# A linear-attention layer: half of each head's weighted sum on GpSimd, and the sums later in the vector engine's turn

## What was changed

GpSimd adds elements 4 to 7 of each group of 8 products to elements 0 to 3, for the numerators, in place, one token tile at a time. The vector engine sums the denominators' groups of 8 in one instruction, and the four that are left of each numerator in one instruction for each tile. The sums and the division stand at the end of the vector engine's turn, behind the norm of i+3, the features of i+2 and the add of i-1; the last add follows the loop. Two semaphores are added.

```diff
+            def pool_fold(pool, i):
+                for part in range(TT):
+                    pool.wait_ge(s["s_prod"], 5 * i + 2 * part + 2)
+                    both = self.prod[:, part, 0:LD, :].rearrange("p v (h e) -> p (v h) e", e=LD)
+                    pool.tensor_tensor(both[:, :, 0:LD // 2], both[:, :, 0:LD // 2], both[:, :, LD // 2:LD], ALU.add) \
+                        .then_inc(s["s_fold"], 1)
...
-                for i in range(B):
-                    f.pool_rstd(pool, i)
+                for i in range(-3, B):
+                    if i + 3 < B:
+                        f.pool_rstd(pool, i + 3)
+                    if 0 <= i:
+                        pool_fold(pool, i)
...
-                wait(dve, s["s_red"], i)
+                wait(dve, s["s_red"], 2 * i)
+                wait(dve, s["s_den"], i)
...
-                dve.tensor_reduce(self.red[:, :, :, :].rearrange("p t v h -> p (t v h)"),
-                                  self.prod[:, :, :, :].rearrange("p t v (h e) -> p (t v h) e", e=LD),
-                                  mybir.AxisListType.X, ALU.add).then_inc(s["s_red"], 1)
-                dve.wait_ge(s["s_red"], i + 1)
+                dve.tensor_reduce(self.red[:, :, LD, :], self.prod[:, :, LD, :].rearrange("p t (h e) -> p t h e", e=LD),
+                                  mybir.AxisListType.X, ALU.add).then_inc(s["s_den"], 1)
+                for t in range(TT):
+                    dve.wait_ge(s["s_fold"], 2 * i + t + 1)
+                    dve.tensor_reduce(self.red[:, t, 0:LD, :].rearrange("p v h -> p (v h)"),
+                                      self.prod[:, t, 0:LD, :].rearrange("p v (h e) -> p (v h) e", e=LD)
+                                      [:, :, 0:LD // 2], mybir.AxisListType.X, ALU.add).then_inc(s["s_red"], 1)
+                dve.wait_ge(s["s_den"], i + 1)
...
+                dve.wait_ge(s["s_red"], 2 * (i + 1))
...
             def dve_features(dve, i):
                 dve.wait_ge(s["s_ln"], i + 1)
                 wait(dve, s["s_cum"], 5 * (i - 1))
+                wait(dve, s["s_prod"], 5 * (i - 1))
...
                     if 0 <= i:
                         dve_weigh(dve, i)
-                        dve_reduce(dve, i)
                     if i + 3 < B:
                         f.dve_norm(dve, i + 3, slot(i + 3))
                     if 0 <= i + 2 < B:
                         dve_features(dve, i + 2)
+                    if 0 <= i - 1:
+                        dve_add(dve, i - 1)
                     if 0 <= i:
-                        dve_add(dve, i)
+                        dve_reduce(dve, i)
+                dve_add(dve, B - 1)
```

More of the change, by code:

```diff
@@ L1527, in __init__ @@
         self.ones = sb("lones", [P, P])
-        names = ("s_proj", "s_mag", "s_eg", "s_ln", "s_sig", "s_soft", "s_qf", "s_kv", "s_cum", "s_prod", "s_red",
-                 "s_eps", "s_inv", "s_o", "s_back", "s_oT", "s_y", "s_x")
+        names = ("s_proj", "s_mag", "s_eg", "s_ln", "s_sig", "s_soft", "s_qf", "s_kv", "s_cum", "s_prod", "s_fold",
+                 "s_den", "s_red", "s_eps", "s_inv", "s_o", "s_back", "s_oT", "s_y", "s_x")
         self.sem = {name: ctx.enter_context(nc.semaphore("l" + name)) for name in names}
```

## The program it belongs to

```python
qf = jax.nn.softplus(q) * (g + 1e-06)
kf = jax.nn.softplus(k)
kv = kf[..., :, None] * v[..., None, :]
kv_cum = jnp.cumsum(kv, axis=2)
z_cum = jnp.cumsum(kf, axis=2)
num = jnp.einsum('bhtd,bhtde->bhte', qf, kv_cum)
den = jnp.einsum('bhtd,bhtd->bht', qf, z_cum) + 1e-06
out = num / den[..., None]
out = out.transpose(0, 2, 1, 3).reshape(B, T, h * dh)
out = out @ Wo.T
```

## The kernel as it stood

| | |
|---|---|
| time before, median of 3 runs | 4461.21 us (4447.51 to 4464.79) |
| the profiled execution's own time, span | 4466.74 us, 4465.0 us |
| mean granted clock of TensorE | 0.813 |
| busy over the span: PE, DVE, ACT, POOL | 83%, 85%, 49%, 57% |
| linear layer's summing instruction, first and last start | 3974.5 and 4151.4 us, 16 of them |
| GpSimd, product of 128x520 in the experts (L1496), mean | 1.07 us |

### Profiler output for the unedited kernel

How to read it: one execution, slowest core, us unless ns; L and a number is a source line. 1 busy time by engine, 2 the same in 40 slices (tenths; PEclk the granted TensorE clock), 3 DMA queues, 4 the chain that set the end, 5 groups by cost and what they waited for, 6 DMA issues and landing times. The chain is left out here.

```text
span 4465.0 us, 85565 instructions
## 1 busy us (share of the span) xinstructions
PE 3692.5 (83%) x19770; PEld 2589.7 (58%) x19770; DVE 3814.2 (85%) x22142; ACT 2195.2 (49%) x7604; POOL 2541.6 (57%) x4867
## 2 busy tenths in 40 slices
PE   4888888888888888888888888888888857989688
PEld 3556555655665565555556555555555536844477
DVE  4999999999999999999999999999999932259522
ACT  2554554555455555555555555555555513335132
POOL 2766776677567766776776677667676712000210
PEclk7887886788678888888888888788788858989599
DMA  3111111111111111111111111111111110000000
GB/s 83 29 29 23 32 27 22 25 32 27 21 26 32 28 27 29 27 27 27 27 27 27 27 27 29 26 29 28 23 29 29 22 41 1 1 1 1 1 1 20
DMA packets 176156, 109.98 MB, mean 25 GB/s; under 512 B 74275, under 2 KB 172710, under 8 KB 175654
## 3 DMA queue, kind: packets, MB, share of 16 engines
q1 hardware_dynamic: 175654, 104.51, 12.0%
HBM read 16.39 MB, written 2.10 MB: 4 GB/s over the span
## 5 line engine op out<-in xcount | busy, mean ns | idle before, releaser
L739 DVE MATCH_REPLACE8 left<-top,left 128x112 f32<-128x112 f32 (+17 forms) x5408 | 1447.9, 281 | 0.0
L753 DVE MAX8 top<-left 128x8 f32<-128x112 f32 (+18 forms) x5600 | 1409.5, 298 | 3.4
L669 ACT COPY pT<-bank 128x128 f32<-128x128 f32 (+11 forms) x1536 | 346.1, 265 | 942.7 <-PE bank L597 937.8
L597 PE MATMUL bank<-spost,e 128*128 128x128 f32 (+15 forms) x2816 | 586.0, 344 | 129.2 <-POOL spost L859 129.2
L857 POOL TENSOR_TENSOR rtotal<-total,minus_one 128x2 f32<-128x2 f32 x512 | 379.6, 741 | 389.7 <-ACT e_early L660 191.9
L590 PE MATMUL bank<-gathered,pre 128*128 128x40 f32 (+31 forms) x2048 | 531.7, 384 | 81.8 <-DMA gathered<-dots 51.2
L597 PEld LDWEIGHTS bank<-spost,e 128*128 128x128 f32 (+15 forms) x2816 | 392.2, 195 | 323.0 <-POOL spost L859 169.1
L842 POOL TENSOR_SCALAR below<-mixed,top 128x136 f32<-128x136 f32 (+8 forms) x576 | 562.8, 988 | 0.0
L739 DVE MATCH_VALUE_LOAD left<-top,left 128x8 f32 x5408 | 479.8, 89 | 5.0
L590 PEld LDWEIGHTS bank<-gathered,pre 128*128 128x128 f32 x2048 | 373.1, 223 | 189.5 <-issue 94.2
L859 POOL TENSOR_SCALAR spost<-post,rtotal 128x128 f32<-128x128 f32 x1024 | 395.6, 396 | 117.2 <-PE bank L597 70.9
(11 more groups left out here) (193 smaller groups left out, 7056.2 us busy)
## 6 DMA issues: line engine op xcount, KB each, us to landing
gathered<-dots SPq DMA_DIRECT2D x32, 144.0 KB
gathered<-dots SPq DMA_DIRECT2D x32, 140.0 KB
gathered<-dots SPq DMA_DIRECT2D x32, 136.0 KB
gathered<-dots SPq DMA_DIRECT2D x32, 132.0 KB
v<-in_mem_v SPq DMA_DIRECT2D x32, 128.0 KB, 2.2
gathered<-dots SPq DMA_DIRECT2D x32, 128.0 KB
ew<-in_ew SPq DMA_DIRECT2D x16, 256.0 KB
gathered<-dots SPq DMA_DIRECT2D x32, 124.0 KB
```

What stands on the lines that cost most here:

```text
L597: last = nc.tensor.matmul(post_bank[n % 2][base(k):base(k) + m, k * P:(k + 1) * P], powers(n)[:, j:j + m], spost[:, n % 2, :], start=True, ...
L669: last = act.copy(pT[half][k][rows, :, at:at + ROWS], post_bank[n % 2][rows, k * P:(k + 1) * P].rearrange("p (h i) -> p h i", i=ROWS))
L739: at[n] = link(dve.match_replace(to, top[:, n % TOPS, r - 8:r], remaining(n, r - 8), TAKEN))
L753: found = dve.max(top[:, n % TOPS, r:r + 8], remaining(n, r))
```

## Measured

The edit cost 1.7% of the run time.

The kernel with the change takes 4533.64 us (median of 4 runs, 4519.54 to 4538.76) against 4457.84 us before (4447.51 to 4464.79): ratio 1.0167, 95% interval 1.0136 to 1.0198. It is 76 us slower. The profiled execution took 4534.61 us, with a span of 4532.9 us, 67.9 us more than the profiled execution before (whose time, 4466.74 us, lay 9 us above the median there).

The account below looks back on a forecast made before the run. The vector engine set the pace (11.27 of 11.48 us a turn); the change's loop would bind at 15.4 us. 13 x 3.9 = +51 us, less about 6 us, net about +45 us, perhaps a few for clock: 4508 us, range 4485 to 4535.

Parts of the forecast that it names:

- the mechanism: Linear layer: the late output closes a loop of one turn, idling the vector engine about 4 us ahead of the features.
- That the loop passes through TensorE's program order: Linear layer: TensorE's turning of output i stands ahead of projection i+3, whose logarithm the features await; 8.4 us.
- The smaller sums: Linear layer, vector engine: the 2.55 us sum becomes three of about 1.7 us together, 0.8 us a turn less.
- GpSimd's folds: Linear layer: two folds, about 1.1 us each, fit under 4.6 us of norm, features and add, costing no wait.
- The length of the loop: Linear layer: 8.4, 3.8, 1.7 and 1.3 us, with gaps 15.4 us a turn against 11.48 us.
- The step that failed: the clock: Linear layer: a lower clock with TensorE idler may add a few us to the net of about +45 us.
- The ends of the layer: End of the linear layer: the late add removes most of 9.8 us of waits for TensorE, about 6 us.
- +51 us: Linear layer, turns 1 to 13: the loop's added idle time, 13 x 3.9 us.
- The other side: Linear layer: projection early enough that the loop doesn't bind; 16 x 0.8 us and 6 us gained, 4443 us; faster 0.05.

## Looking back

### Why the prediction was right, and what it mis-sized

The forecast was 4508 us, range 4485 to 4535, slower with chance 0.87: 47 us over the kernel before. Measured were 4534 us, 76 us (ratio 1.0167) over it. The direction and the mechanism held. The slowdown was forecast too small, mainly as TensorE's lower clock was counted at some 2 us, and the time lies only 1.4 us inside the upper edge of the range; one of the four runs, 4538.76 us, lies outside it.

**The main cause.** Putting the vector engine's sums at the end of its turn closes a loop of one turn of the linear layer, which has 16 turns, one for each sequence: output i, TensorE's transposes, product with Wo and projection of sequence i+3, ScalarE's functions (the last that the features need is a logarithm), features of i+3 by the vector engine in the next turn, sums, output i+1. The vector engine idles 87.6 us in the layer ahead of the features for ScalarE's logarithm (18.9 us before), and the layer takes 269.3 us instead of 203.0 us. With the new order alone, without GpSimd's fold, the kernel is slower by 1.81% and the layer takes 282.4 us. With the fold alone, in the old order, the kernel is faster by 0.65% (interval 0.33 to 0.98%) and the layer takes 191.8 us. With the projection put ahead of the output in TensorE's program and the rest of the change kept, the kernel is slower by only 0.56% and the layer takes 224.9 us.

**That the loop passes through TensorE's program order.** The projection of i+3 needs nothing of output i; it only stands behind it. The Trainium skill (PSUM — Partial Sum Buffer, Engine vs sequencer instructions) says that matmuls start and complete in program order. By that rule the late output holds back a projection that doesn't use it, and the trace agrees: the projection's input was copied by 4037.62, but TensorE sat idle 1.30 us for the output until 4038.51, and the projection started at 4040.68, behind the transposes and the product with Wo. With the projection put ahead of them, the waits ahead of the features fell from 96.0 us to 38.3 us. What is left there is another loop, of 12.9 us: TensorE waits for the vector engine's add, and the projection stands behind that wait.

**The smaller sums.** One instruction of 2.55 us was forecast to become three of 1.7 us together. They took 0.41 us and, for the last two, 1.27 us, so 1.7 us. The size was right. The gain is real but small beside the loss: the sums lie on the loop, so with the new order and the one long sum the turns were 17.7 us and the layer 282.4 us, against 17.0 us and 269.3 us with the change. In the old order the fold brought the turn from 11.48 to 11.07 us, half of the 0.8 us forecast, as the vector engine's add then waited for TensorE.

**GpSimd's folds.** The forecast was 1.1 us each, hidden under other work of the vector engine. They took 1.27 us each, and the sums waited 0.0 us for them. Right as to the wait. Not foreseen: the two norm instructions beside the fold took 1.53 us instead of 0.59 us, which is about as much as the sums became shorter. It fell into idle time.

**The length of the loop.** The forecast added it up from the old trace, at full clock: 8.4 us from the start of the transposes to the logarithm's end, 3.8 us for features and add, 1.7 us for the sums, 1.3 us to the output's end, 15.4 us with gaps. With TensorE's clock held at 1.00 by extra matmuls the turn was 14.97 us: 8.0 us from the start of the transposes (4037.00) to the logarithm's end (4045.00), 6.5 us from the features' start (4045.03) to the next output's end (4051.51), where the forecast had 6.8 us, and 0.5 us from the output's end to the transposes. So the dependence was read rightly from the old trace, and the sum was 0.4 us too long.

**The step that failed: the clock.** The forecast allowed "a few" us, some 2, for a lower clock in the whole layer. After the change the 13 turns with a full loop took 17.0 us each ((4209.00 - 3987.83) / 13), at a clock of 0.75; at 1.00 they took 14.97 us. That is 2.0 us a turn, 26 us over 13 turns, of which the forecast had counted nearly nothing. The transposes, the product and above all the projection lie on the loop, so a lower clock lengthens exactly what the rest waits for: in a turn of 17.79 us with the change there are 11.3 us from the output's end to the features, against 8.5 us at 1.00, and 6.5 us from there to the next output's end in both. Three stretches of the kernel with the change show its two levels, 0.50 being 1.2 GHz and 1.00 being 2.4 GHz (start and end of the stretch and its length in us; busy us and number of instructions of PE, PEld, DVE, ACT and POOL; granted clock; DMA share; GB/s):

```profile
4030.00:4038.30 8.30, 4.87 (x17) 2.25 (x15) 6.21 (x13) 4.01 (x5) 0.00 (x0) 0.91 0.00 0
4039.60:4049.50 9.90, 9.84 (x16) 4.37 (x17) 3.73 (x7) 3.40 (x8) 3.09 (x3) 0.50 0.01 2
4050.80:4056.00 5.20, 3.91 (x15) 1.87 (x13) 5.13 (x11) 1.03 (x3) 0.00 (x0) 1.00 0.00 0
```

In the first stretch the clock is 1.00 up to 4036.6 and 0.50 from 4037.0 on. Ahead of this fall TensorE had idled 2.34 us for the add (until 4035.94); the 1.30 us for the output came behind it. At 0.50 TensorE was then busy almost without a gap (9.84 of 9.90 us), and the clock rose again. That idle time is what brings the clock down is shown by the extra matmuls, which fill it: with them the clock stayed at 1.00 in the turns looked at and was 0.96 over the layer (0.75 without). The Trainium skill (TensorE: Matmul & The Clock Gate, What's actually happening) says that the default state is throttled and that activity releases it; the trace agrees, as extra matmuls whose result nobody reads held the clock at 1.00.

**The ends of the layer.** The forecast took 6 us off for the add's waits for TensorE. These fell by 7.6 us, from 9.8 to 2.2 us. Besides, the late sums move work from behind the output to ahead of it, so the two ends have to be taken together: between the output of turn 13 and the last add there are 17.4 us instead of 29.0 us, 11.7 us less, and the first output came 30.7 us instead of 22.6 us after the first features, 8.2 us more. Together that is -3.5 us. The sum closes: 13 turns of 17.01 instead of 11.65 us are +69.8 us, +8.2 us, -11.7 us, in all +66.3 us for the layer, where the forecast had +51 us and -6 us.

**The other side.** The forecast's rival was a projection early enough for the loop not to bind, with 4443 us, 18 us under the kernel before. It isn't so here. The nearest to it, the fold in the old order, took 4453 us, 19 us under the kernel before as measured beside it (4472 us).

### What to carry to other kernels

Before an instruction is moved later within a software pipeline, follow its result through the other engines' program orders, not only through its readers: what stands behind its reader in an in-order queue waits too, and if the moved instruction then stands behind something that this queue feeds, the turn becomes as long as that whole chain. Add the chain up from the old trace; if it exceeds the turn, work saved off the chain brings nothing. And when matmuls lie on such a chain, count them at the lower clock as well, because the idle time that the chain makes can lower it, as here.

### What the runs showed of the hardware

The norm of the next input (L1095, from SBUF to SBUF, 128x128) is held up by GpSimd's fold (L1673). Weighings that read PSUM (L1699) beside the same fold are not. The kernel with the change:

```profile
4040.49 2.50 POOL L1673 TENSOR_TENSOR lprod<-lprod 128x512 f32<-128x512 f32 x2 [0.30 <-DVE lprod L1693]
...
4041.46 0.41 DVE L1699 TENSOR_TENSOR lprod<-bank,lkv 128x256 f32<-128x256 f32 x1
4041.79 1.53 DVE L1095 TENSOR_SCALAR xh<-x,mv,rstd 128x128 f32<-128x128 f32 x2
```

The kernel with the late order and no fold, where the pair takes 0.59 us:

```profile
4021.65 0.59 DVE L1095 TENSOR_SCALAR xh<-x,mv,rstd 128x128 f32<-128x128 f32 x2
```

The kernel with the projection ahead of the output in TensorE's program alone, where the norms begin later in the fold:

```profile
4053.64 2.50 POOL L1673 TENSOR_TENSOR lprod<-lprod 128x512 f32<-128x512 f32 x2 [0.30 <-DVE lprod L1693]
...
4055.67 0.82 DVE L1095 TENSOR_SCALAR xh<-x,mv,rstd 128x128 f32<-128x128 f32 x2
```

With the change the two norms begin 1.20 us before the folds end and end 0.33 us after them (4043.32 against 4042.99); in the last kernel they begin 0.47 us before that end and end 0.35 us after it (4056.49 against 4056.14). A norm alone takes 0.34 us. So in both the first norm waits out the rest of the fold and isn't slowed in proportion. The Trainium skill (SBUF — State Buffer, SBUF: two separate sides) says that the port pair that the vector engine and GpSimd share is an exclusive lock and not a split of bandwidth: of GpSimd's instruction and one of the vector engine's that needs the pair, whichever starts first has it for the whole instruction. The trace agrees, as the end of the norms follows the fold's end and not their own start. Not every instruction of the vector engine from SBUF to SBUF is held up: with the fold in the old order the denominators' sum (L1705) took 0.42 us beside it, and 0.41 us without a fold beside it.

```profile
4020.43 2.50 POOL L1673 TENSOR_TENSOR lprod<-lprod 128x512 f32<-128x512 f32 x2 [0.30 <-DVE lprod L1693]
...
4021.85 0.42 DVE L1705 TENSOR_REDUCE lred<-lprod 128x32 f32<-128x256 f32 x1
```

The longer norm cost nothing with the change, since the vector engine idled behind it.
